# A mixture-of-experts kernel: all up weights stay on the chip, and VectorE copies each tile's to a fixed buffer

## What was changed

All twelve experts' up weights are loaded once, at the start, into one SBUF tensor WU (24 KB a partition). For each tile VectorE copies the 128x512 that belong to its expert, at a slice given by a register, into one of three buffers WT, from which the matmuls read; the copy for tile i+2 follows the bias addition of tile i-2. The SyncE queue no longer fetches weights, and the nine GpSimd operations that made an early table for the first four fetches are gone. The loads of the down weights of experts 4 to 11 come later. Result groups go from six buffers to four. To make room, several tensors share memory: masks of the routing steps become views of larger ones. In the last phase the row numbers (`rows`) are worked out in a call of their own behind the weight copy.

```diff
-NW = 8
+NW = 3
-NYS = 6
+NYS = 4
@@ tables_next
-    if n == 0 and k == 2:
-        return 1
-    if n and k == 1:
-        return GROUP0[n]
-    return next_group(i)
+    if n == 0 and k in (2, 6):
+        return k // 4 + 1
+    if k == NTL[n] - 2 and n + 1 < NPH:
+        return GROUP0[n + 1]
+    return next_group(i) if n or k > 7 else None
@@ buffers
-        WU = [sb(f"WU{i}", [P, HID]) for i in range(NW)]
-        WD = sb("WD", [P, E, HID])
+        WU, WD = sb("WU", [P, C, E * D]), sb("WD", [P, E, HID])
+        WT = [sb(f"WT{i}", [P, C, D]) for i in range(NW)]
...
-        OH = sb("OH", [P, NR, K, 4, E], BF16)
+        OH = OHf[:, 0:NR * K * 4 * E].rearrange("p (q k t e) -> p q k t e", k=K, t=4, e=E)
...
-        gt, ge, stp = sb("gt", [P, E, NTT]), sb("ge", [P, ML, E]), sb("stp", [P, E])
+        gt = MK[:, :, :].rearrange("p t e -> p (t e)").rearrange("p (e t) -> p e t", t=NTT)
+        ge = tk16[:, :, :, :].rearrange("p t k e -> p (t k) e")[:, 0:ML, :]
+        stp = sb("stp", [P, E])
@@ SyncE queue
             for x in range(E):
-                e.dma_start(WD[:, x, :].rearrange("p (c d) -> p c d", d=D),
-                            a["ffn_Wdown"][x].rearrange("(c p) d -> p c d", p=P)).then_inc(s_wdn, 16)
+                e.dma_start(WU[:, :, D * x:D * (x + 1)], a["ffn_Wup"][x].rearrange("p (c d) -> p c d", d=D)).then_inc(s_wup, 16)
+            load_down(0, 4)
...
-            def load_w(i):
...
-                if i >= NW:
-                    e.wait_ge(s_up, i - NW + 1)
-                e.dma_start(WU[i % NW][:], wup[bass.ds(w_at[k % 4], P), :]).then_inc(s_w[i % NW], 16)
...
-            for i in range(4):
-                load_w(i)
+            load_down(4, E)
...
-                for x in (4, 5, 6) if i == 0 else (i + 6,):
-                    if x < NI:
-                        load_w(x)
@@ TensorE, up
-                e.wait_ge(s_w[i % NW], 16 * (i // NW + 1))
+                e.wait_ge(s_wt0, i + 1)
...
-                    x = e.matmul(HB[i % 2][:, c * P:(c + 1) * P], WU[i % NW][:, c * P:(c + 1) * P],
+                    x = e.matmul(HB[i % 2][:, c * P:(c + 1) * P], WT[i % NW][:, c, :],
@@ VectorE
+            def weight(i):
+                n, k = TILES[i]
+                if i >= NW:
+                    e.wait_ge(s_up, i - NW + 1)
+                e.tensor_copy(WT[i % NW][:], WU[:, :, bass.ds(bd_at[(GROUP0[n] + k // 4, k % 4)], D)]).then_inc(s_wt0, 1)
...
             first()
+            turn_x(0)
+            e.wait_ge(s_wup, 16 * E)
+            for i in range(NW - 1):
+                weight(i)
             e.wait_ge(s_bd, 16)
-            turn_x(0)
             for i in range(NI):
                 for x in downs(i):
                     bias_down(x)
                 if tables_next(i) is not None:
                     turn_x(tables_next(i))
+                if i + NW - 1 < NI:
+                    weight(i + NW - 1)
+                if TILES[i] == (3, 1):
+                    rows(GROUP0[3])
+                elif TILES[i][0] == 3 and next_group(i) is not None:
+                    rows(next_group(i))
                 for step in SLOTS["V"][i]:
                     side(step)
```

More of the change, by code:

```diff
@@ L362, in macaron_kernel @@
         XN = sb("XN", [P, NTT, DXW])
-        wgate, wgc, avg = sb("wgate", [P, E]), sb("wgc", [P, E]), sb("avg", [P, P])
+        wfdT, wfo, scrap = sb("wfdT", [P, D]), sb("wfo", [P, D]), sb("scrap", [P, D])
+        wgate, wgc, avg = sb("wgate", [P, E]), sb("wgc", [P, E]), scrap
         wat = {n: sb("w_" + n, [P, D]) for n in ("Wg", "Wi", "Wfg", "Wfu", "Wfd", "Wo")}
@@ L377, in macaron_kernel @@
         toki, ytki = sb("toki", [P, NTT], I32), sb("ytki", [P, NT[3]], I32)
-        iopi, iop = sb("iopi", [P, P], I32), sb("iop", [P, P], F16)
+        iopi, iop = wfo[:, :].bitcast(I32), sb("iop", [P, P], F16)
         iotpi, iotp = sb("iotpi", [P, NTL[0]], I32), sb("iotp", [P, NTL[0]], F16)
@@ L385, in macaron_kernel @@
         OH16 = sb("OH16", [P, NTT, K, E], BF16)
+        OHf = OH16[:, :, :, :].rearrange("p t k e -> p (t k e)")
         MF1, run1, MG1 = (sb(n, [P, E, NF], BF16) for n in ("MF1", "run1", "MG1"))
@@ L403, in macaron_kernel @@
         SG = sb("SG", [P, NTL[0]], U32)
-        ge0, EFf, ei0 = sb("ge0", [1, 4, E]), sb("EFf", [1, 4]), sb("ei0", [1, 4])
-        eF = sb("eF", [1, 4], U32)
         EFp, eip = sb("EFp", [1, NTL[0]]), sb("eip", [1, NTL[0]])
@@ L409, in macaron_kernel @@
         pad = sb("pad", [P, DXW])
-        bur = sb("bur", [E * C, P])
-        bor = [sb(f"bor{i}", [1, D]) for i in range(3)]
+        bur = wfdT[0:E * C, :]
+        bor = [sb(f"bor{i}", [1, D]) for i in range(2)] + [scrap[0:1, :]]
         bob = [sb(f"bob{i}", [1, D], BF16) for i in range(3)]
         BO3 = sb("BO3", [3, D], BF16)
-        wfdT, wfo = sb("wfdT", [P, D]), sb("wfo", [P, D])
         sT, tg, ag = ([sb(f"{n}{c}", [P, 512]) for c in range(NR)] for n in ("sT", "tg", "ag"))
-        OH = sb("OH", [P, NR, K, 4, E], BF16)
+        OH = OHf[:, 0:NR * K * 4 * E].rearrange("p (q k t e) -> p q k t e", k=K, t=4, e=E)
         M = [sb(f"M{c}", [P, E, 4], BF16) for c in range(NR)]
@@ L420, in macaron_kernel @@
         SLF4 = sb("SLF4", [P, NR, K, 4])
-        SLD4, SLT4, SLH4 = (sb(n, [P, 3, K, 4]) for n in ("SLD4", "SLT4", "SLH4"))
-        tk4 = sb("tk4", [P, 3, K, 4, E], BF16)
+        SLD4, SLT4, SLH4 = (SL[:, x:x + 3, :].rearrange("p q (k t) -> p q k t", k=K) for x in (20, 23, 26))
+        tk4 = OHf[:, NR * K * 4 * E:(NR + 3) * K * 4 * E].rearrange("p (q k t e) -> p q k t e", k=K, t=4, e=E)
         SY = [sb(f"SY{n}", [P, len(SEQS[n]), K, 4], U32) for n in range(NPH - 1)]
-        M01, SL2, tk = sb("M01", [P, 4, E]), sb("SL2", [P, 4, E]), sb("tk", [P, K, 4, E])
+        tk = SL[:, 0:4 * K, :].rearrange("p (k t) e -> p k t e", k=K)
+        M01, SL2 = SL[:, 4 * K:4 * K + 4, :], SL[:, 4 * K + 4:4 * K + 8, :]
         dV, eV = sb("dV", [P, MT, K]), sb("eV", [P, MT, K])
@@ L468, in macaron_kernel @@
             "s_xn", "s_tp", "s_te", "s_lg", "s_m", "s_ct", "s_sx", "s_taba", "s_tab", "s_dV", "s_eV", "s_sy", "s_ep"))
-        s_l0, s_wc, s_xna, s_xnb, s_xnc, s_m0, s_ct0, s_sl0, s_ck, s_end, s_tab0, s_tf, s_oh, s_ot, s_to, s_inv, s_sg = (
-            sem(n) for n in ("s_l0", "s_wc", "s_xna", "s_xnb", "s_xnc", "s_m0", "s_ct0", "s_sl0", "s_ck", "s_end", "s_tab0", "s_tf",
+        s_l0, s_wc, s_xna, s_xnb, s_xnc, s_m0, s_ct0, s_sl0, s_ck, s_end, s_tab0, s_oh, s_ot, s_to, s_inv, s_sg = (
+            sem(n) for n in ("s_l0", "s_wc", "s_xna", "s_xnb", "s_xnc", "s_m0", "s_ct0", "s_sl0", "s_ck", "s_end", "s_tab0",
                              "s_oh", "s_ot", "s_to", "s_inv", "s_sg"))
@@ L476, in macaron_kernel @@
         s_pad = [None] + [sem(f"s_pad{n}") for n in range(1, NPH)]
-        s_w = [sem(f"s_w{i}") for i in range(NW)]
+        s_wup, s_wt0 = sem("s_wup"), sem("s_wt0")
         s_xl = [sem(f"s_xl{i}") for i in range(NXL)]
@@ L494, in macaron_kernel @@
         ov = out.rearrange("b s d -> (b s) d").rearrange("(t p) d -> p t d", p=P)
-        wup = a["ffn_Wup"].rearrange("e p n -> (e p) n")
         WDf = WD[:, :, :].rearrange("p e n -> p (e n)")
@@ L573, in _, with load_down @@
         def _(e):
-            w_at, pad_at = {}, {}
+            pad_at = {}
             def load_x(q):
                 e.dma_start(X[:, 4 * q:4 * q + 4, :], xv[:, 4 * q:4 * q + 4, :]).then_inc(s_x[q], 16)
+            def load_down(a0, b0):
+                for x in range(a0, b0):
+                    e.dma_start(WD[:, x, :].rearrange("p (c d) -> p c d", d=D),
+                                a["ffn_Wdown"][x].rearrange("(c p) d -> p c d", p=P)).then_inc(s_wdn, 16)
             e.dma_start(wgate[:], a["ffn_Wg"]).then_inc(s_wg, 16)
@@ L759, in _ @@
             e.memset(ones[:], 1.0).then_inc(s_lt, 1)
[L762 to L782, removed]
             a_top, x_top, row_top, k_top = (e.to_reg(n) for n in (ZERO, T, E * CAP - 1, K * NT[3] * P - 1))
@@ L1999, in turn_x, with rows @@
                 e.wait_ge(*tables_of(n, g))
+                for j, v in enumerate(table(e, eD, n, g, D * (E - 1))):
+                    bd_at[(m, j)] = v
+            def rows(m):
+                n, g = GROUPS[m]
+                k = size(n, g)
                 if n == 3:
@@ L2018, in turn_x @@
                                     ).then_inc(s_row, 1)
-                for j, v in enumerate(table(e, eD, n, g, D * (E - 1))):
-                    bd_at[(m, j)] = v
             def bias_down(i):
```

## What the kernel has to compute

```python
def ffn(x, Wg, Wup, bup, Wdown, bdown):            # D = 128, H = 512, E = 12, K = 3
    topw, sel = top_k(x @ Wg, 3)
    cw = scatter(softmax(topw), sel)               # weight of each expert for each token
    h = gelu(einsum('bsd,edh->ebsh', x, Wup) + bup)
    y = einsum('ebsh,ehd->ebsd', h, Wdown) + bdown
    return einsum('bse,ebsd->bsd', cw, y)

x = x + 0.5 * ffn(layernorm(x), ...)
x = x + attn(layernorm(x), ...)   # gate * (x Wi + bi), a decaying sum over time, norm, gated FFN, Wo
x = x + 0.5 * ffn(layernorm(x), ...)
```

## Baseline

| | |
|---|---|
| time, median of 3 runs | 938.19 us (934.76 to 941.57) |
| profiled execution | 934.89 us, span 933.2 us |
| busy: TensorE, VectorE, ScalarE, GpSimd | 640.2, 368.2, 414.9, 414.9 us |
| DMA moved | 128.15 MB, 137 GB/s over the span |
| mean granted TensorE clock | 0.809 |

### Profiler output for the unedited kernel

One profiled execution on the slowest core, in us unless ns is written; L12 is line 12 of the kernel. 1 busy time (PEld: TensorE's weight loads), 2 busy tenths in 40 slices (PEclk: granted clock), 3 DMA queues, 4 the chain that ended last, 5 costly groups with the idle time before them and its releaser, 6 DMA issues.

```text
span 933.2 us, 17709 instructions
## 1 busy us (share of the span) xinstructions
PE 640.2 (69%) x4527; PEld 581.0 (62%) x4527; DVE 368.2 (39%) x1755; ACT 414.9 (44%) x1289; POOL 414.9 (44%) x433
## 2 busy tenths in 40 slices
PE   6477658674793139988764125996775638888897
PEld 6467658672792138877654115885665637887794
DVE  8555734320110027876443013695543126121224
ACT  3354454440560027865341013783542434454565
POOL 1533563657017730034357754005435365666652
PEclk9677779895796559997786557997877769999998
DMA  8772434552473226442353223443323636666573
GB/s 239 214 207 80 147 108 132 157 166 75 144 243 108 62 65 179 141 138 71 113 159 90 73 71 114 140 132 101 96 60 90 188 86 198 178 184 195 175 255 117
DMA packets 125193, 128.15 MB, mean 137 GB/s; under 512 B 16927, under 2 KB 89173, under 8 KB 125096
## 3 DMA queue, kind: packets, MB, share of 16 engines
q1 hardware_dynamic: 109096, 99.47, 36.5%
q0 software_dynamic: 13024, 26.11, 9.5%
q10 hardware_dynamic: 2976, 1.44, 0.5%
HBM read 92.92 MB, written 34.75 MB: 137 GB/s over the span
## 4 chain that ended last, share of the span: by engine, by line
PE 36%; another core or an unknown queue 29%; DVE 13%; issue 11%; ACT 4%; POOL 2%; DMA 2%; ACTq 1%; DVEq 0%; POOLq 0%; SPq 0%
PE ps L1039 14%; PE ps L1026 14%; POOL yk L843 2%; ACT hT L1197 2%; PE ps L889 2%; PE ps L915 2%; DVE Ys L2029 1%; PE ps L996 1%; DVE X L1316 1%; DVE YG L1695 1%; DVE st L1260 1%; PE ps L940 1%; PE ps L957 1%; PE ps L958 1%
## 5 line engine op out<-in xcount | busy, mean ns | idle before, releaser
L1197 ACT ACTIVATE hT<-ps,BU 128x128 f32<-128x128 f32 x900 | 254.2, 373 | 355.3 <-remote 225.6
L1026 PE MATMUL ps<-xT,WU 128*128 128x128 f32 x1800 | 279.2, 301 | 126.1 <-issue 72.8
L1026 PEld LDWEIGHTS ps<-xT,WU 128*128 128x128 f32 x1800 | 251.2, 213 | 146.1 <-issue 145.6
L1039 PE MATMUL ps<-WD,hT 128*128 x1800 | 273.0, 297 | 99.9 <-issue 56.8
L1039 PEld LDWEIGHTS ps<-WD,hT 128*128 128x128 f32 x1800 | 245.9, 210 | 111.8 <-issue 111.5
L815 POOL DMA_INDIRECT xs<-XN,SX x144 | 145.1, 1008 | 239.5 <-issue 209.9
L2029 DVE TENSOR_TENSOR Ys<-ps,BD 128x128 f32<-128x128 f32 x225 | 63.7, 289 | 474.3 <-remote 280.1
L832 POOL DMA_INDIRECT YG<-ys,SY x132 | 133.0, 1008 | 87.5 <-DMA ys<-Ys 47.9
L843 POOL DMA_INDIRECT yk<-Ys,row x71 | 71.2, 1003 | 70.0 <-DVE Ys L2029 60.1
L1170 ACT ACTIVATE xT<-ps 128x512 f32<-128x512 f32 (+1 forms) x52 | 31.1, 597 | 51.9 <-remote 43.1
L802 POOL DMA_INDIRECT xl<-xnc,SG x24 | 24.3, 1011 | 36.7 <-DVE SG L1950 17.5
(11 more groups left out here) (374 smaller groups left out, 596.6 us busy)
## 6 DMA issues: line engine op xcount, KB each, us to landing
WU<-in_L_ffn_Wup_dram SPq DMA_DIRECT2D x225, 256.0 KB
ys<-Ys SPq DMA_DIRECT2D x41, 256.0 KB
xl<-xs SPq DMA_DIRECT2D x94, 64.0 KB
xl<-xs SPq DMA_DIRECT2D x71, 66.0 KB
WD<-in_L_ffn_Wdown_dram SPq DMA_DIRECT2D x12, 256.0 KB, 4.5
YG<-yk SPq DMA_DIRECT2D x4, 768.0 KB
xs<-XN,SX POOLq DMA_INDIRECT x144
YG<-ys,SY POOLq DMA_INDIRECT x132
```

The costliest lines, as they stand in the source:

```text
L1026: x = e.matmul(HB[i % 2][:, c * P:(c + 1) * P], WU[i % NW][:, c * P:(c + 1) * P], xT[m % 2][:, j * P:(j + 1) * P], start=True, stop=True)
L1039: x = e.matmul(YB[i % 2][:, 0:D], hT[i % 3][:, c * P:(c + 1) * P], WDf[:, bass.ds(r + c * P, P)], start=(c == 0), stop=(c == C - 1))
L1197: x = e.activation(hT[i % 3][:, c * P:(c + 1) * P], HB[i % 2][:, c * P:(c + 1) * P], ACT.Gelu, bias=BU[:, bass.ds(b + c, 1)])
```

## Expected

The prediction saw no single bounding engine: TensorE in short stretches, two starved stretches with GpSimd issuing gathers, and VectorE busy between them. Sum: 938 + 11 (copies) + 4 (start) - 8 (less traffic) = 945 us, range 893 to 980.

## On the chip

Change in run time: +2.4%.

The changed kernel took 963.91 us against 938.16 us for the kernel before on the same chip (10 runs each): ratio 1.0245, 95% interval 1.0207 to 1.0284. It is slower by 26 us in the medians and by 23 us by the ratio. DMA traffic fell from 128 to 72 MB.

The account below looks back on a forecast made before the run.

Parts of the forecast that it names:

- Loads of weights are not on the path, so their removal gives back little (8 us): Weight loads: they kept up with TensorE at full rate; removing 225 gives back perhaps 8 us in transfer waits.
- The wait on weight loads that might have hidden in the gaps before the up matmuls: Before the up matmuls: any unnamed wait on weight loads could hide only in 72.8 us of unexplained gaps.
- The two stretches in which tiles nearly stop: 290 to 340 and 500 to 550 us: DMA is three quarters idle, so their 100 us stay.
- the rival that rested on them: In those stretches, weight loads and gathers share queues; half of 100 us regained, about 890 us; faster overall had chance 0.36.
- A copy takes 0.35 to 0.7 us, 79 to 158 us in all: VectorE: 225 added copies of 128x512 at 0.35 to 0.7 us each, 79 to 158 us of work.
- Most of it hides, 11 us show: VectorE idles 474 us; copies show only in routing and attention of roughly 90 tiles, a quarter of 0.5 us each.
- The start costs 4 us: Kernel start: loading all weights brings 2 MB more before the first down matmul, about 4 us partly hidden.

## Review

### Why the prediction was right on the whole, and which terms were mis-sized

The main cause: the 225 copies on VectorE cost more than the traffic that they save. Without the copies the changed kernel took 0.9953 of the time before (0.9927 to 0.998); with them 1.0245 (1.0207 to 1.0284) on a second chip and 1.0177 (1.0128 to 1.0226) on a third. The difference of 2.2 to 2.9%, 21 to 27 us, is theirs. The prediction of 945 us, in a range of 893 to 980, had the side and the reason right, though it was little surer of slower (0.42) than of faster (0.36). It took about a quarter of the loss: 7 us against 26 measured.

- *Loads of weights are not on the path, so their removal gives back little (8 us).* Right, and still too much. Traffic fell from 128 to 72 MB (225 loads of 256 KB are 59.0 MB, not 57.6), and all that the change brings without the copies is 0.5%, about 4 us. The wait on weight loads that might have hidden in the gaps before the up matmuls was hardly there: without loads and copies TensorE was idle there for 123.6 us, against 126.1 before.
- *The two stretches in which tiles nearly stop stay as they are.* Right, and the rival that rested on them (half of 100 us regained, 890 us) fell. From 285 to 335 and from 510 to 560 us the changed kernel did three tiles and one, where the kernel before did one in each of its two stretches, with DMA busy 0.23 and 0.19 and no weight load under way. Whatever holds the engines while GpSimd issues gathers back to back, it isn't the traffic of the weights.
- *A copy takes 0.35 to 0.7 us, 79 to 158 us in all.* Right: 428 ns, 96 us. The Trainium skill (VectorE: DVE Perf Modes, Mode 2×_2P) says that a copy with one float32 input from SBUF can use both read ports and give two results a cycle, where an operation with two tensors can't. The trace agrees. A copy of 128x512 took 417 ns and one of 128x16 168 ns in the median, 0.50 ns an element ((417 - 168) / 496), while the two-input operation of 128x512 took 692 ns.
- *Most of it hides, 11 us show.* Too small by half or more: this is the term that was mis-sized, and it has two parts. Copies that TensorE never waited for cost 1.0092 - 0.9953 = 1.4%, 13 us: a sixth of the 76 us by which VectorE's busy time grew (370 to 446 us). That much the estimate nearly had (11), but no run shows whether it arises where the estimate put it, in the tiles with routing and attention. What it left out is the place. Each copy stood in VectorE's queue behind whatever step of routing or of the sequence layer VectorE was in, and the up matmul, which before ran while VectorE was late, now waited for it, 136 us in all. With copies of 128x16, which take 0.17 us, the kernel was at 1.0112 (1.0081 to 1.0144); with the same short copies issued one tile earlier, at 1.0029 (1.0012 to 1.0046): 0.8%, 8 us for the place alone. With the full copies issued one tile earlier, ratio 1.0108 (1.0056 to 1.0159), the up matmuls waited for copies 7.9 us in place of 136.
- *The start costs 4 us.* Too large: the first up matmul came at 37.9 us in place of 37.0, and the first down matmul at 49.9 us in both kernels. This error and the 8 us for less traffic nearly cancel: together the two terms gave -4 us, and the change without the copies measured -0.5%, about as much. That they agree is luck.

The sum by these runs is -0.5 + 1.4 + 0.8 = 1.7%, with the first two terms from one chip and the place from another, where the changed kernel measured 1.77%. Without the place it is 0.9%, and the kernel with the full copies one tile earlier measured 1.1%. The 2.45% of the chip of the result is above the sum; the intervals overlap by little, and why the chips differ is open. A rival to the work on VectorE was that copies block GpSimd's transfers. The Trainium skill (SBUF — State Buffer, SBUF: two separate sides) says that a float32 copy in that mode locks GpSimd out of a shared port, so that transfers issued by GpSimd wait for their descriptors. Here that mattered little. GpSimd's back-to-back transfers started 1.341 us apart after the change against 1.332 before, 3 us over 359 of them. And with 225 sums of 413 ns in place of unwaited copies the time was no lower, 1.016 (1.0122 to 1.0198) against 1.0079 (1.0043 to 1.0116) on the same chip. Whether sums cost more than copies is open: their medians are 0.3% apart.

Also open is how the 1.4% splits between the length of a copy and the mere instruction: 225 unneeded copies of 168 ns, issued early, still stood 0.8% above no copies (1.0029 against 0.9953, two chips).

### What to carry to other kernels

Before work is moved from an idle queue to an engine with slack, look at where that engine stands when the result is wanted: a 0.17 us copy behind 2 us of other steps was waited for about as long as a 0.43 us one. Issue it as early as its buffers allow; here three buffers allowed one tile more than was used, and that alone took the matmuls' wait from 136 to 7.9 us. And a transfer that no wait in the trace names can be worth little to remove, however many megabytes it moves: here 56 MB fewer gave 0.5%.

### What the runs showed of the hardware

While GpSimd issued indirect transfers back to back (1.3 us apart), TensorE in the kernel before ran single matmuls of 0.37 us some 2.1 us apart within one tile, and the profile shows nothing that it waited for between them ("issue"). The granted clock was 0.50 of full speed there, that is 1.2 GHz. The timeline of TensorE, then of ScalarE's next instructions, before:

```profile
308.27 0.37 PE L1026 MATMUL ps<-xT,WU 128*128 128x128 f32 x1 [0.21 <-issue]
310.38 0.37 PE L1026 MATMUL ps<-xT,WU 128*128 128x128 f32 x1 [1.73 <-issue]
312.48 0.37 PE L1026 MATMUL ps<-xT,WU 128*128 128x128 f32 x1 [1.73 <-issue]
313.88 0.37 PE L1026 MATMUL ps<-xT,WU 128*128 128x128 f32 x1 [1.02 <-issue]
341.28 1.14 ACT L1197 ACTIVATE hT<-ps,BU 128x128 f32<-128x128 f32 x4 [34.56 <-remote]
```

ScalarE ran four gelus in 1.14 us after 34.56 us of idle time whose end the profile can put down to no instruction or transfer ("remote"), though the last up matmul ahead of them had ended at 314.25 us. In the kernel with 56 MB fewer loads such stretches are there as before. What holds the engines in them was not tried.
